# The first norm's TensorE units placed behind the rank products of an edge sort

### What does this kernel compute?

```python
def _layernorm(x, axis=-1, eps=1e-05):
    m = jnp.mean(x, axis=axis, keepdims=True)
    v = jnp.var(x, axis=axis, keepdims=True)
    return (x - m) / jnp.sqrt(v + eps)

def _L0_gnn_ref(x, W, bias, edge_row, edge_col, edge_val):
    h = x @ W
    msgs = h[edge_col] * edge_val[:, None]
    agg = jax.ops.segment_sum(msgs, edge_row, num_segments=N_NODES)
    return agg + bias

x = x + _L0_gnn_ref(_layernorm(x, axis=-1), L0_gnn_W, L0_gnn_bias, src, dst, edge_weight)
...
```

### What does the change do?

TensorE's program issues all 75 rank products without a norm unit between them. All 26 units follow, in the loop that stood there for the last 9, behind the small products of the owner table. Nothing else is edited.

```diff
                 t = 0
                 for b in range(EB):
                     rank(b)
-                    if b > NORM_AT + 1 and b % 3 == 2:
-                        norm.tensor(pe, (ld_w, 16), t)
-                        t += 1
                 pe.wait_ge(s_later, len(SETS))
                 pe.wait_ge(s_took, EB)
                 for s, (first, n) in enumerate(SETS):
...
                 last.then_inc(s_own, 1)
                 for t in range(t, NT + 1):
                     norm.tensor(pe, (ld_w, 16), t)
                 pe.wait_ge(norm.s_out, NT)
                 perm.tensor(pe)
```

### What did one profiled run look like?

One profiled execution on the slowest core, in us unless ns is written; L12 is line 12 of the kernel. 1 busy time (PEld: TensorE's weight loads), 2 busy tenths in 40 slices (PEclk: granted clock), 3 DMA queues, 4 the chain that ended last, 5 costly groups with the idle time before them and its releaser, 6 DMA issues. The chain is left out here.

```text
span 2791.1 us, 52462 instructions
## 1 busy us (share of the span) xinstructions
PE 2298.5 (82%) x13931; PEld 2048.3 (73%) x13931; DVE 1289.2 (46%) x3729; ACT 947.4 (34%) x2790; POOL 1267.4 (45%) x1325
## 2 busy tenths in 40 slices
PE   6999869988959766777567775678765999999999
PEld 4899868887858635777457775477663899999988
DVE  8799967876444353343434434334435512110121
ACT  5799978874002241000220000400003323323322
POOL 1477647773004354777337775177770011111051
PEclk9999989999859978999789997889986799999999
DMA  3100023332129833333223333143340579999821
GB/s 83 42 3 4 19 66 104 103 104 58 33 67 333 282 109 110 104 104 105 47 88 104 105 105 77 54 111 104 104 103 3 154 250 330 325 326 328 279 85 59
DMA packets 238318, 347.28 MB, mean 124 GB/s; under 512 B 55463, under 2 KB 187512, under 8 KB 237816
## 3 DMA queue, kind: packets, MB, share of 16 engines
q1 hardware_dynamic: 175366, 195.80, 21.7%
q0 software_dynamic: 59584, 146.82, 19.3%
q10 hardware_dynamic: 3250, 3.20, 0.4%
HBM read 306.68 MB, written 38.59 MB: 124 GB/s over the span
## 5 line engine op out<-in xcount | busy, mean ns | idle before, releaser
L852 POOL DMA_INDIRECT z_or_messages<-h_rows,agg_idx x672 | 638.3, 950 | 317.1 <-issue 190.4
L883 PE MATMUL ps<-z_or_messages 128*128 128x125 f32 x2688 | 381.4, 302 | 195.6 <-DMA z_or_messages<-h_rows,agg_idx 143.0
L883 PEld LDWEIGHTS ps<-z_or_messages 128*128 128x128 f32 x2688 | 360.1, 214 | 218.6 <-issue 148.4
L1533 POOL DMA_INDIRECT moe_room<-h_rows,moe_inverse x112 | 105.6, 943 | 555.7 <-PE ps L1623 391.9
L825 ACT CAST agg_idx<-slots 128x4 int32 (+1 forms) x233 | 45.8, 196 | 896.7 <-PE ps L883 475.6
L910 DVE TENSOR_TENSOR h_features<-h_features,ps 128x250 f32 x336 | 139.2, 414 | 399.7 <-PE ps L883 322.8
L1792 ACT ACTIVATE moe_room<-ps,moe_b 128x128 f32<-128x128 f32 x560 | 163.1, 367 | 364.0 <-PE ps L1635 363.8
L1635 PE MATMUL ps<-moe_room 128*128 128x128 f32 x2240 | 272.9, 277 | 5.8 <-issue 3.5
L1635 PEld LDWEIGHTS ps<-moe_room 128*128 128x128 f32 x2240 | 260.5, 193 | 12.6 <-issue 7.4
L852 POOL DMA_INDIRECT agg_room<-h_rows,agg_idx x224 | 215.2, 961 | 108.6 <-issue 65.2
L1647 PE MATMUL ps<-moe_room 128*128 128x256 f32 x1120 | 260.9, 380 | 0.9 <-issue 0.7
(11 more groups left out here) (317 smaller groups left out, 3577.3 us busy)
## 6 DMA issues: line engine op xcount, KB each, us to landing
moe_room<-in_L_ffn_W1p_dram SPq DMA_DIRECT2D x56, 1024.0 KB, 6.3
moe_room<-in_L_ffn_W2p_dram SPq DMA_DIRECT2D x56, 1024.0 KB, 7.2
moe_room<-in_L_ffn_w_dram SPq DMA_DIRECT2D x112, 256.0 KB, 4.8
expert_out<-moe_room SPq DMA_DIRECT2D x112, 128.0 KB, 5.3
z_or_messages<-h_rows,agg_idx POOLq DMA_INDIRECT x672, 2.8
h_rows<-moe_xn SPq DMA_DIRECT2D x10, 625.0 KB
h_rows<-layer_rows SPq DMA_DIRECT2D x48, 128.0 KB, 1.7
agg_room<-h_rows,agg_idx POOLq DMA_INDIRECT x224
```

The lines of the kernel that those rows point to most:

```text
L852: self.pg.nc.gpsimd.indirect_dma_start(self.G[:, k, :], None, self.pg.H, bass.IndirectOffsetOnAxis(ap=self.idx[:, k:k + 1], axis=0)).then_ ...
L883: last = nc.tensor.matmul(out[:, c, :], self.G[:, k, c * 128:(c + 1) * 128], self.S[:, k, :], start=(u == 0), stop=(u == PAIR - 1))
```

### How long did it take before?

| | |
|---|---|
| time, median of 3 runs | 2795.62 us (2793.62 to 2797.3) |
| the profiled execution: time | 2793.18 us |
| the profiled execution: span | 2791.1 us |
| granted TensorE clock, mean | 0.911 |
| busy share of the span | PE 82%, PEld 73%, DVE 46%, POOL 45%, ACT 34% |
| the next stage takes its first tile of edges (ScalarE, line 825) | 357.65 us into the span |

### What was expected?

The prediction took TensorE's permutation, startable only behind the last norm unit, to bound the sort: 25.0 us for 17 exposed units less 6.4 us from the ranks gives 18.6 us, so 2795.6 + 18.6 = 2814.2 us, range 2808 to 2819 us.

### Faster or slower?

Slower: a run takes 0.65% more time than it did.

| | before | all units behind |
|---|---|---|
| time, median of 4 runs each | 2796.46 us (2793.62 to 2800.41) | 2813.77 us (2813.08 to 2818.26) |
| the profiled execution: time, span | 2793.18, 2791.1 us | 2818.26, 2816.2 us |
| granted TensorE clock, mean | 0.911 | 0.907 |

The ratio is 1.0065, 95% interval 1.0049 to 1.008: slower, by 14 to 22 us. The two medians differ by 17.3 us.

The account below looks back on a forecast made before the run.

Parts of the forecast that it names:

- The permutation is the path, the scatter is not: End of the sort: TensorE's permutation starts 18.6 us later, can't catch up, and shifts the merge and later stages by 18.6 us.
- The strongest rival: At the merge: scatter and reload set it, permutation's delay absorbed, 2789.2 us; given little, faster by over 0.2% 0.02.
- the scatter end 6.4 us earlier: GpSimd's scatter behind the ranks: it ends about 6.4 us earlier, as the ranks do, near 333.5 us.
- What a moved unit costs: Between last rank and permutation: 17 more uncovered units at 1.47 us each cost 25.0 us.
- What the ranks give back: In the rank loop: VectorE's 12 waits for a rank product vanish, so the ranks end about 6.4 us earlier.

### Why was the prediction right, and what it missed?

The main cause of the measured slowdown is that 17 more norm units (each a transpose of one tile and a product of the one before it) stand, uncovered, between the last rank and the permutation that sets the end of the sort: they add 25.9 us there, and the earlier end of the ranks gives back only 7.7 us.

- **The permutation is the path, the scatter is not.** I had said that the merge of the scattered and the permuted edges, with which the stage ends, waits for TensorE's permutation, which can't catch up. It held. There are six traces: of the kernel before, of the changed one, and of four variants. In all six the next stage's first tile comes 16.8 to 16.9 us behind the read of the permutation's result, whether the scattered table's reload was issued 31 us ahead of that read (the changed kernel) or 1.5 us after it (the kernel before with ScalarE's store deferred). The strongest rival, a delay absorbed because the scatter sets the merge, would have left 2789 us; the kernel took 2813.77 us. I had the scatter end 6.4 us earlier. Its last issue came 11.3 us earlier, for a reason that isn't shown, and the kernel gained nothing by it.
- **What a moved unit costs.** I had priced 17 units at 1.47 us, 25.0 us. They measured 25.9 us: 17 periods of 1.46 us make 24.8 us, and the other 1.1 us falls in the first units, during which TensorE was granted 0.50. With 9 of them moved the permutation's result came 11.1 us later, and with all 17 it came 21.4 us later, 1.2 to 1.3 us net for each. With ScalarE's store deferred by one unit in the changed kernel, the period fell from 1.46 to 1.19 us and the 26 units took 5.9 us less. The same edit in the kernel before, where 9 units stand exposed, took 2.0 us off them. So ScalarE set the period: its 0.6 us to normalise, two copies of 0.35 to 0.37 us, which overlap a little, and 0.34 us idle, at the store, behind its own copy.
- **What the ranks give back.** I had taken the 6.4 us that VectorE waited for rank products; the ranks ended 7.7 us earlier. The wait was the larger part. The median rank copy was also a little shorter, 581 ns against 592, which makes 0.8 us over 75 of them; the last 0.5 us is not accounted for. This term was undersized by 1.3 us.
- **The step that was missing is the clock.** I had held every TensorE duration constant. Without units beside the ranks TensorE was granted 0.50, the 1.2 GHz level, behind the last rank, and the owner table's small products, which stand between the ranks and the units, took 4.2 us instead of 2.5. The first units were still at 0.50, which goes with the 1.1 us above. In the permutation's first microseconds it was at 0.50 again, and the permutation took 234.4 us instead of 232.8. Together these add 4.4 us. The Trainium skill, "TensorE: Matmul & The Clock Gate", section "What's actually happening", says that "the default state is throttled, and activity releases the throttle". The trace agrees as far as the clock fell behind the stretch in which 22 matmuls stood where 36 had stood. With dummy products between the ranks, 35 stood there, and the clock still fell, from 88 us on (0.57 over 88 to 90 us). So the count of matmuls alone doesn't account for the fall, and what does is open. The clock is a side term and not the cause: if everything that TensorE did at the lower grants were on the path, the lost clock would cost 5.1 us, an estimate from above, of 21.4. With the dummy products the permutation's result still came 19.9 us later than before.
- **The sum.** I had 25.0 - 6.4 = 18.6 us. The stage measured 25.9 - 7.7 + 1.7 + 1.6 = 21.5 us in its terms, 21.4 us at the next stage's first tile. The medians differ by 17.3 us, with an interval of 14 to 22 us. The forecast of 2814.2 us lies 0.4 us from the measured median, and that closeness is luck: the clock's 4.4 us were absent, the ranks' gain was 1.3 us too small, and the medians differ by 4 us less than the stage does. Against the kernel before, the stages behind took between 3.6 us less and 4.7 us more in the traces of the variants; what makes them scatter was not tried, and there is one trace of each kernel. The stated range of 2808 to 2819 us was also a little narrower than its own bounds, which give 2806.7 to 2819.8 us.

A reading aid: in the ranks, 78 to 84 us, TensorE's matmuls fell from 36 to 22. They look busy for 6.00 us before and 5.24 us after, hardly a difference, while its weight loads fell from 4.96 to 1.94 us. The Trainium skill, "Trainium Kernel Development and Optimization", section "Performance Expectations", calls matmul busy time a bad metric for how close a kernel is to roofline, because matmuls are pipelined, and the share of weight loads a good one. This trace agrees as far as the weight loads show the drop and the matmuls' busy time hardly does.

### What carries over to other kernels?

Here work that stood between the products of a loop delayed that loop a little, and the same work behind the loop delayed everything that waited for the last of it. Price both: here a unit among the ranks cost the ranks 0.45 us (7.7 us over 17), and the same unit behind them cost 1.5 us (25.9 us over 17), since it was then paced by a hand-over with ScalarE that nothing covered. When two branches run from one point, as the scatter and the permutation did, an edit that speeds one and slows the other is worth what it does to the slower: the scatter's table was ready to be reloaded 11 us earlier, and the kernel gained nothing by it.

### What did the runs show of the hardware that I had not expected?

- A hand-over on one engine costs time of its own: in the changed kernel ScalarE was idle for 0.34 us in each unit, because it waited for its own copy to finish before it issued the store. With the store issued one unit later, this wait fell from 7.9 us in all to 0.2.
- The clock at the start of the permutation fell to 0.50 in three of six traces (the changed kernel, with and without dummy products, and the kernel before with its store deferred) and stayed at 1.00 in the other three, though TensorE waits there in all six. It made the permutation 1.5 to 1.9 us longer, enough to hide a gain of 1.6 us at its start. Why it fell in some and not in others isn't shown.
- Two dummy products to three ranks, and eight behind the last, did not hold the clock at 1.00. The mean over 84 to 92 us rose from 0.58 to 0.79, and the stretch at the lower level came behind the owner table's products. The mean was 0.79 as well in the changed kernel with its store deferred, which had no dummy products.
